# Attention work of two batches regrouped around the end of a feed-forward and the first rounds of a cross-attention

### What does this kernel compute?

```
x = x + gated_linear_attention(ln(x))
x = x + cross_attention_0(query=ln(x), ctx, ctx, mask)   # 16 heads of 8, 77 keys
x = x + ffn_0(ln(x))      # <- 8 experts, two chosen per token; silu(gate) * up, then down
x = x + attention(ln(x))  # <- one head of 128, causal, softmax over a whole batch's scores
x = x + cross_attention_1(query=ln(x), ctx, ctx, mask)   # <- 16 heads of 8, 77 keys
x = x + ffn_1(ln(x))      # 8 experts with a capacity, two chosen per token
```

```
scores = jnp.where(causal, q @ k.T / scale, NEG_INF)
m = jnp.max(scores, axis=(-2, -1), keepdims=True)
e = jnp.exp(scores - m)
return e / jnp.sum(e, axis=(-2, -1), keepdims=True) @ v
```

### What was edited?

In the feed-forward, VectorE's two closing parts of batch 0's attention and the moments of its next normalization move forward by up to one unit, and the last of the 16 down products goes to bank 6, with no wait for the addition of the unit before. In layer 1, the scores of tile 1 come after the projections of batch 1's attention and ahead of its raw scores; VectorE takes tile 1's row maxima before the attention's maximum, and tile 2's before the attention's total. Tile 0's third turn moves from round 2 to round 1, and the transposes and the query of batch 1 move behind the turns of round 3.

```diff
--- before.py
+++ after.py
@@ -76,6 +76,11 @@
 
 
 UNITS = [(b, e) for b in range(B) for e in range(E0)]
+def down_bank(i):
+    return 6 if i == len(UNITS) - 1 else 4
+
+
 LEVEL_BANK = ((5, 6), (7, 4))
 VREP_AT = (((3, 0), (3, 2 * P), (1, 0)), ((0, 0), (0, 2 * P), (3, 0)))
 
@@ -514,19 +519,20 @@
                             ln_out(LN_ATT, 1)
                             attention(1, 0)
                             attention(1, 1)
-                        if i == 3:
-                            ln_out(LN_X1, 1)
-                    if 2 + (l == 0) <= i <= NT:
+                    if 3 <= i <= NT:
                         turned_probs(l, i - 2, 2)
                     if (l, i) == (0, 1):
                         probs_exp(l, i)
                     if 1 <= i <= NT:
                         turned_probs(l, i - 1, 0)
-                        if i == TPB - 1:
+                        if (l, i) == (0, TPB - 1):
                             query(l, 1)
                         turned_probs(l, i - 1, 1)
-                    if (l, i) == (0, 1):
+                    if i == 1:
                         turned_probs(l, 0, 2)
+                    if (l, i) == (1, TPB - 1):
+                        ln_out(LN_X1, 1)
+                        query(l, 1)
                     if i == NT:
                         ln_out(LN_F1 if l else LN_F0, 0)
                     if i >= 4 and i % 2 == 0:
@@ -903,6 +909,10 @@
                         sc = banks[:, at:at + NG, 0:GK].rearrange("p m (h k) -> p m h k", h=GH)
                         mx = rowmax[:, g % 2, :].rearrange("p (m h) -> p m h", m=NG)
                         dve.tensor_reduce(mx, sc, AX.X, ALU.max).then_inc(s.rmax, 1)
+                        if (l, i) == (1, 1):
+                            attention(1, 1)
+                        if (l, i) == (1, 2):
+                            attention(1, 2)
                         dve.wait_ge(s.rmax, g + 1)
                         if g >= 2:
                             dve.wait_ge(s.pT, NJ * (g - 1))
@@ -928,9 +938,6 @@
                     else:
                         if i == 0:
                             attention(1, 0)
-                            attention(1, 1)
-                        if i == 1:
-                            attention(1, 2)
                         if i == 2:
                             attention(1, 3)
                             dve.wait_ge(s.x_att, B)
@@ -958,6 +965,9 @@
                             ln_norm(LN_ATT, 0, X)
                         if (i, c) == (E0 + 3, 0):
                             attention(0, 0)
+                        if (i, c) == (E0 + 7, 0):
+                            dve.wait_ge(s.x_att, 1)
+                            ln_moments(LN_X1, 0, X)
                 if i >= 1:
                     b, e = UNITS[i - 1]
                     dve.wait_ge(s.down, i)
@@ -965,7 +975,7 @@
                         dve.wait_ge(s.x_ffn, i - 1)
                     for j in range(TPB):
                         t = b * TPB + j
-                        last = dve.scalar_tensor_tensor(out=X[:, t, :], in0=bank[4][:, j * P:(j + 1) * P],
+                        last = dve.scalar_tensor_tensor(out=X[:, t, :], in0=bank[down_bank(i - 1)][:, j * P:(j + 1) * P],
                                                         scalar=coef[:, t, e:e + 1], in1=X[:, t, :], op0=ALU.mult, op1=ALU.add)
                     last.then_inc(s.x_ffn, 1)
                 if i == 2:
@@ -982,11 +992,10 @@
                     attention(0, 1)
                 if i == E0 + 7:
                     ln_norm(LN_X1, 0, X)
+                if i == E0 + 5:
+                    attention(0, 2)
                 if i == E0 + 6:
-                    attention(0, 2)
                     attention(0, 3)
-                    dve.wait_ge(s.x_att, 1)
-                    ln_moments(LN_X1, 0, X)
             dve.wait_ge(s.x_ffn, len(UNITS))
             ln(LN_ATT, 1, X)
             cross(1)
@@ -1297,32 +1306,35 @@
                         if i == 0:
                             ln(LN_X0, 1)
                             scores(l, 1)
-                    elif i < NT:
+                    elif i < NT and (l, i) != (1, 1):
                         scores(l, i)
 
                     if l:
                         if i == 0:
                             warm(4, bank[5])
                             ln(LN_ATT, 1)
-                            for part in range(6):
+                            for part in range(3):
+                                attention(1, part)
+                            scores(l, 1)
+                            for part in range(3, 6):
                                 attention(1, part)
                         if i == 1:
                             pe.wait_ge(s.a_raw, 3 * B)
                         if i == 2:
                             attention(1, 6)
-                        if i == 3:
-                            ln(LN_X1, 1)
-                    if 2 + (l == 0) <= i <= NT:
+                    if 3 <= i <= NT:
                         turn(l, i - 2, 2)
                     if 5 <= i < NT and i % 2:
                         project(l, (i - 5) // 2)
                     if 1 <= i <= NT:
                         turn(l, i - 1, 0)
-                        if i == TPB - 1:
+                        if (l, i) == (0, TPB - 1):
                             query(l, 1)
                         turn(l, i - 1, 1)
-                    if (l, i) == (0, 1):
+                    if i == 1:
                         turn(l, 0, 2)
+                    if (l, i) == (1, TPB - 1):
+                        ln(LN_X1, 1)
                     if i == NT + 1:
                         pe.wait_ge(s.pT_ready, NJ * NT * (l + 1))
                         router(l, 0)
@@ -1407,11 +1421,11 @@
                 if i >= 1:
                     b, e = UNITS[i - 1]
                     pe.wait_ge(s.hid, C0 * i)
-                    if i >= 2:
+                    if 2 <= i < len(UNITS):
                         pe.wait_ge(s.x_ffn, i - 1)
                     for j in range(TPB):
                         for c in range(C0):
-                            last = mm(bank[4][:, j * P:(j + 1) * P], hid[:, (i - 1) % 2, c, j * P:(j + 1) * P],
+                            last = mm(bank[down_bank(i - 1)][:, j * P:(j + 1) * P], hid[:, (i - 1) % 2, c, j * P:(j + 1) * P],
                                       ffn0_sb[:, e, 2, c * P:(c + 1) * P], start=(c == 0), stop=(c == C0 - 1))
                     last.then_inc(s.down, 1)
             ln(LN_X1, 0)
```

### Where does the old version spend its time?

One profiled execution on the slowest core, in us unless ns is written; L12 is line 12 of the kernel. 1 busy time (PEld: TensorE's weight loads), 2 busy tenths in 40 slices (PEclk: granted clock), 3 DMA queues, 4 the chain that ended last, 5 costly groups with the idle time before them and its releaser, 6 DMA issues.

```text
span 308.8 us, 5384 instructions
## 1 busy us (share of the span) xinstructions
PE 276.8 (90%) x2064; PEld 214.2 (69%) x2068; DVE 185.2 (60%) x509; ACT 139.2 (45%) x259; POOL 58.5 (19%) x75
## 2 busy tenths in 40 slices
PE   8799997869998889999999997797699888989994
PEld 3489884546665677988878886466456554789994
DVE  3338988585666466476654638764838736833322
ACT  2754012348667444362553463265557734143410
POOL 4008882392000100100000000100100011193000
PEclk9999997988999999999999999997899989999999
DMA  7680007200000000000000005800000000000002
GB/s 231 230 359 0 1 2 213 63 0 0 2 0 3 2 0 0 2 0 3 0 0 2 0 3 199 345 2 0 0 2 0 2 2 1 0 2 0 3 0 68
DMA packets 4089, 13.46 MB, mean 44 GB/s; under 512 B 241, under 2 KB 2320, under 8 KB 3680
## 3 DMA queue, kind: packets, MB, share of 16 engines
q1 hardware_dynamic: 2832, 10.66, 9.0%
q0 software_dynamic: 1232, 2.47, 2.9%
HBM read 12.60 MB, written 0.52 MB: 43 GB/s over the span
## 4 chain that ended last, share of the span: by engine, by line
PE 67%; DVE 15%; ACT 8%; issue 5%; DMA 2%; POOL 1%; SPq 0%; DVEq 0%; ACTq 0%; POOLq 0%
PE banks L1038 58%; PE banks L1258 5%; DVE rowmax L905 2%; PE banks L1056 2%; DMA X<-in_x 2%; DVE stats L647 2%; DVE region_c L909 2%; PE banks L1469 1%; DVE X L968 1%; ACT nT L403 1%; ACT region_c L464 1%; DVE region_a L956 1%; ACT L572 1%; DVE amax L862 1%; DVE moments L651 1%
## 5 line engine op out<-in xcount | busy, mean ns | idle before, releaser
L1038 PE MATMUL banks<-region_a 128*128 128x128 f32 (+2 forms) x316 | 43.8, 291 | 0.5 <-DVE region_a L1023 0.5
L1038 PEld LDWEIGHTS banks<-region_a 128*128 128x128 f32 x316 | 40.4, 199 | 3.2 <-DVE region_a L1023 0.8
L572 ACT ACTIVATE region_a<-banks 128x512 f32<-128x512 f32 x32 | 19.0, 598 | 41.8 <-PE banks L1038 41.8
L956 DVE TENSOR_TENSOR region_a<-banks,region_a 128x512 f32<-128x512 f32 x32 | 21.7, 687 | 23.8 <-ACT region_a L572 23.6
L1258 PE MATMUL banks<-early_sb,region_c 128*103 128x128 f32 (+1 forms) x192 | 30.6, 300 | 4.8 <-ACT region_c L464 2.0
L1258 PEld LDWEIGHTS banks<-early_sb,region_c 128*103 128x103 f32 (+1 forms) x192 | 24.4, 168 | 13.2 <-issue 6.6
L1038 PEld LDWEIGHTS banks<-region_b,region_a 128*128 128x128 f32 x256 | 30.9, 192 | 3.6 <-issue 2.4
L1038 PE MATMUL banks<-region_b,region_a 128*128 128x128 f32 x256 | 31.3, 275 | 1.8 <-DVE X L968 1.8
L905 DVE TENSOR_REDUCE rowmax<-banks 128x16 f32<-128x1232 f32 x16 | 23.0, 1437 | 11.5 <-PE banks L1038 11.3
L1038 PE MATMUL banks<-xhi,whi 128*128 128x512 f32 x64 | 27.4, 429 | 1.4 <-DVE region_a L956 1.3
L909 DVE TENSOR_TENSOR region_c<-banks,rowmax 128x1232 f32<-128x1232 f32 x16 | 23.1, 1441 | 5.3 <-PE banks L1258 4.8
(11 more groups left out here) (166 smaller groups left out, 450.8 us busy)
## 6 DMA issues: line engine op xcount, KB each, us to landing
region_e<-in_ffn SPq DMA_DIRECT2D x1, 4096.0 KB, 12.5
region_b<-in_ffn SPq DMA_DIRECT2D x1, 3072.0 KB, 10.1
whi<-in_ffn POOLq DMA_DIRECT2D x1, 2048.0 KB, 8.7
work_sb<-in_work SPq DMA_DIRECT2D x1, 1257.0 KB, 10.4
X<-in_x SPq DMA_DIRECT2D x2, 256.0 KB, 4.8
region_a<-in_glamask SPq DMA_DIRECT2D x1, 512.0 KB, 8.0
out<-X SPq DMA_DIRECT2D x2, 256.0 KB, 2.4
early_sb<-in_early SPq DMA_DIRECT2D x1, 448.5 KB, 3.4
```

Source lines behind the costliest of these rows:

```text
L572: act.activation(gact[:, u % 2, :], bank[2 * (u % 2)][:, :], ACT.Silu).then_inc(s.act, 1)
L956: dve.tensor_tensor(hid[:, i % 2, c, :], bank[2 * (u % 2) + 1][:, :], gact[:, u % 2, :], ALU.mult).then_inc(s.hid, 1)
L1038: return pe.matmul(o, lhsT=l, rhs=r, start=start, stop=stop, **kw)
```

### How long did it take before?

| | |
|---|---|
| median of three runs | 309.01 us |
| profiled execution, its time / its span | 310.74 / 308.8 us |
| TensorE busy (matmul) | 276.8 us, 90% of the span |
| VectorE, ScalarE, GpSimd busy | 185.2, 139.2, 58.5 us |
| chain that ended last | PE 67%, DVE 15%, ACT 8%, issue 5% |
| mean granted clock of TensorE | 0.972 |

### What was predicted before the run?

The prediction took TensorE, never short of work for long, to wait in order for VectorE. It weighted the rounds' gain to 2 us and added 1 us from the feed-forward: 306.0 us, range 304.0 to 308.3.

### What happened to the run time?

The kernel now needs 1.1% less time.

The changed kernel took 306.22 us, the median of 20 runs (304.11 to 309.21), against 310.26 us of the kernel before in as many runs (308.14 to 312.53). The ratio is 0.9891, 95% interval 0.9864 to 0.9917, about 3.4 us; it compares the runs in the fast state, so it is not the quotient of the two medians (0.987, 4.0 us). The profiled execution took 305.52 us with a span of 303.2 us, and the mean granted clock went from 0.972 to 0.983. Of the 5.6 us between the two spans, 1.64 us lie ahead of VectorE's addition of the feed-forward's unit 13 (185.86 before, 184.22 after). Most of that is not the change's doing: from 50 to 54 us, far ahead of every changed instruction, TensorE's granted clock averaged 0.57 before and 1.00 after. So the parts are read as distances from one instruction to the next.

What follows compares the result with a forecast made beforehand.

Steps and rivals of the forecast that it cites:

- Its sum for the rounds: Layer 1's cross-attention: 0.8 us gained at the old clock, 3.8 us if it stays up; weighted about equally, 2 us.
- The last down product no longer waits for the addition of unit 14: End of first feed-forward: bank 6 and earlier VectorE parts remove a 1.79 us wait; gain 0.9 to 1.1 us.
- The second scores, made earlier, fill the wait of 2.21 us ahead of the third scores, while the 20 products of the attention start where they did: Layer 1: VectorE takes their maximum earlier; the 2.21 us wait is mostly filled; the 20 products start roughly where they did.
- The wait of 2.28 us for batch 1's normalized rows goes: Layer 1: three turns ahead remove this 2.28 us wait; against it, the late query makes fifth scores wait an estimated 1.8 us.
- Tile 0's third turn: Layer 1: this turn mostly fills the 2.21 us wait ahead of the third scores.
- The clock: Layer 1: if it stays up, 1.7 us saved in the 20 products and as much behind, 3.8 us in all.
- the late query's wait: Layer 1: batch 1's query comes last in its round, so fifth scores wait for it and ScalarE's copy, an estimated 1.8 us.

Runs made afterwards that it cites:

- the two later sets of runs: Follow-up runs compared with the kernel before on the same chip: four variants of six executions each on one chip, two of twelve each on another.
- the three other variants in the same set: Changed kernel with last down product back in bank 4 (ratio 0.9882), round 3 in old order (0.9829), or second scores behind the raw scores (0.9813).

### Why was the prediction right?

The forecast was 306.0 us, in a range of 304.0 to 308.3 us, and faster; measured were 306.22 us against 310.26 us, ratio 0.9891 (0.9864 to 0.9917). **The main cause is the end of the first feed-forward**: from VectorE's addition of unit 13 (the 14th of the 16 units) to the first scores of layer 1's cross-attention it took 11.39 us before and 9.70 us after. With this part of the change alone the stretch took 9.71 us and the kernel 305.94 us against 309.0 us of the kernel before, ratio 0.9913 (0.9871 to 0.9956), which is most of the whole gain. The rest is a smaller gain in the rounds behind it, from the first to the fifth of those scores, and a clock of TensorE that fell less often to its lower level.

The total came out with some luck. The forecast's gain was 3.0 us from 309.01 us; measured were 4.0 us between the medians (3.4 us by the ratio), but from 310.26 us, so the absolute time lay nearer than the gain. Its sum for the rounds was also loose: 0.8 us at the old clock and twice 1.7 us from the clock make 4.2 us and not the 3.8 us written, and the mean with 0.8 us is then 2.5 us, or 2.3 us from 3.8 us, where it took 2 us. Term by term:

- **The last down product no longer waits for the addition of unit 14: right, and too small.** The forecast was 0.9 to 1.1 us, because the transposes behind it were taken to start only when batch 0's normalization had ended, at about 193.1. Measured were 1.69 us. Before, the transposes at 194.06 stood in TensorE's list behind the last product (192.20), not behind the normalization, which had ended at 193.08; and after, they start at 190.66, while VectorE still normalizes (189.85 to 190.96), tile by tile. The addition of unit 14 moves too, by 0.5 us, as less stands ahead of it, where the forecast had left the normalization behind it at its old time. With the last product put back in bank 4 it waited 1.31 us and the stretch took 10.91 us: the bank makes 1.21 us, VectorE's order 0.48 us. These are distances in the traces; the time of that run, ratio 0.9882 (0.983 to 0.9934), is too coarse to show 1.2 us.
- **The second scores, made earlier, fill the wait of 2.21 us ahead of the third scores, while the 20 products of the attention start where they did: the step that failed.** That wait went, and one of 1.74 us came ahead of the 20 products, which started 14.93 us after the first scores instead of 13.68 us. VectorE takes tile 1's maximum ahead of the attention's, whose last step started 10.69 us after the first scores (204.61) where it had been at 9.78 us (207.03), and ScalarE copies a third turn ahead of the exponentials. With the second scores put back alone, the 20 products started at 14.36 us and first to fifth scores took 26.49 us instead of 27.07 us: the early scores cost 0.58 us. With the third turn put back alone, the products started at 14.10 us.
- **The wait of 2.28 us for batch 1's normalized rows goes: right on the wait, not on its worth.** With the old order of that round put back alone, a wait of 1.89 us returned and first to fifth scores took only 0.24 us longer, as the late query's wait was gone in turn. That one was 0.78 us, where the forecast set an estimated 1.8 us against the gain; from the start of the query's products to the fifth scores it was 1.90 us, but the products themselves are work that TensorE has in either order.
- **Tile 0's third turn was counted as filler only.** It also frees VectorE: with it put back alone VectorE waited 4.04 us for it, and first to fifth scores took 27.88 us instead of 27.07 us, the largest gain of a part of the rounds. Free of falls of the clock, the rounds took 25.45 us in the new order, and about 26.06 us in the old, put together from stretches without a fall: 0.6 us. With one fall each, though in different places, it was 27.07 and 27.37 us: 0.3 us. The forecast had 0.8 us at the old clock, and mostly from another part.
- **The clock, more than half of the forecast's gain in the rounds: about right as an average, for no reason that the forecast had.** The forecast laid the low clock of the 20 products to the wait of 2.21 us ahead of the third scores. With the feed-forward's part alone that wait stood there unchanged and the 20 products took 2.50 us, against 4.13 us before; in the changed kernel it was gone and they took 4.12 us. With the last product back in bank 4 and the same wait of 1.74 us ahead of them, they took 2.50 us and the rounds 25.45 us. So neither wait fixes the fall, which costs 1.3 to 1.6 us.

The parts shown in the traces add up to 1.69 us and 0.3 to 0.6 us, 2.0 to 2.3 us at as many falls of the clock. The times agree, with the kernel before taken from the two later sets of runs, which have the clock of each run: at a mean granted clock of 0.978 nine runs of the kernel before have a median of 309.56 us and five of the changed one 307.58 us, 2.0 us apart; at 0.983 it is 307.97 us in four and 305.47 us in ten, 2.5 us apart. The rest of the 3.4 to 4.0 us, some 1 to 2 us, is about what one fall costs: the changed kernel's 20 runs have a median clock of 0.983, the 34 runs of before in those sets 0.978. Why the clock falls less often is open, and the mean clock of a whole execution does not say that these rounds make the difference: it also falls elsewhere, and one fall of the kernel before that the changed one lacked came at 50 to 54 us, ahead of all that was changed. The feed-forward's part alone had a median clock of 0.983 as well, so the rounds' new order isn't needed for it, but no run tells whether that kernel's shorter waits or only where they come is the reason.

### What carries over to other kernels?

Ask of a wait that a reorder removes what the engine meets next: here a wait of 2.21 us returned as 1.74 us a few instructions on, and one of 1.89 us was worth 0.24 us, while a bank of its own for the last product, at the end of a stage, gave its wait back nearly whole (1.21 of 1.31 us). When the clock falls and rises within a stretch, compare two traces by distances between the same instructions and at as many falls, or the clock will be taken for the change. And look in each engine's list for who stands behind the instruction that waits: VectorE's residual was held by a turn that it did not use.

### What did the runs show of the hardware?

Near-identical instructions met different clocks: with the last product in bank 6 or in bank 4, the list from the first scores on and the wait of 1.74 us ahead of the 20 products are the same, and the profiled execution of one ran the 20 products at the lower level (0.61 over 4 us, 4.12 us), that of the other at full clock (2.50 us). The same holds for the old order with its wait of 2.21 us: 4.13 us before the change, 2.50 us with the feed-forward's part alone. The Trainium skill, TensorE: Matmul & The Clock Gate, section "What's actually happening", says that the gate's watch of TensorE's activity runs freely and does not start with the kernel; these profiles agree with that, though none of them shows the gate itself.

Filling a wait may still bear on it over many runs. With six products on constants in that wait of 1.74 us, 1.47 us of work that nothing uses, the kernel took 303.04 us, ratio 0.9766 (0.9721 to 0.981), and none of its six runs had a mean clock under 0.983, where 9 of the 18 runs of the three other variants in the same set did (ratios 0.9813 to 0.9882). The Trainium skill, TensorE: Matmul & The Clock Gate, section "What's actually happening", says that "the default state is throttled, and activity releases the throttle"; the direction of these runs agrees with it, but six runs do not prove the cause. In the profile of the filled kernel the clock did not fall in the rounds nor 50 to 56 us after the first scores, where the changed kernel's did; but that later fall was missing as well with the third turn put back alone and with the feed-forward's part alone, where nothing was filled, and the filled kernel's profile has as many falls in all as the changed kernel's, three, all in the first 72 us.
